# First phase of a Mamba-plus-MLP layer: masking, weighting and skip of the scores rearranged, normalisations moved to ScalarE, loops written out

## What was changed

In the first phase:

- Decay: a constant matrix with -32768 where the mask is zero is added to the exponent by a third matmul into `p_d` (through an identity), so the exponential gives zero there. The GpSimd product `mdt` (mask times dt) goes.
- Scores: four `scalar_tensor_tensor` of 128 columns on VectorE, one for each head, multiply the scores by dt and by the decay in place in PSUM. Before, two products of 512 columns did that.
- Skip: D times identity is made once (`skip`), and one addition of 512 columns on VectorE puts it on. Before, four `scalar_tensor_tensor` of 128 columns did that in every tile.
- The normalisation of the input (`normalise`) and that of the residual (`xhat`) go from VectorE to ScalarE.
- The copy `xb32` on VectorE goes: its readers read `cx` itself.

In both phases the hardware loops over blocks 1 and 2 are written out, and the semaphore increments that stood apart between two waits (`waits_apart`) go.

```diff
# TensorE, front
-                nc.tensor.matmul(p_d[:, :], after[:, :], flat(r_lo[:, :, :]), start=False, stop=True)\
+                nc.tensor.matmul(p_d[:, :], after[:, :], flat(r_lo[:, :, :]), start=False, stop=False)
+                nc.tensor.matmul(p_d[:, :].rearrange("p (h q) -> p h q", h=HEADS), ident_r[:, :], over_heads(below[:, :]), start=False,
+                                 stop=True)\
                     .then_inc(s["d_ps"].sem, 1)
-                t.wait_ge(s["xb_copied"].sem, s["xb_copied"].at(i, q + 1))
+                if q == 0:
+                    t.wait_ge(s["silu_made"].sem, s["silu_made"].at(i, 2))
...
-                    ins = nc.tensor.transpose(p_tr[:, n * P:(n + 1) * P], xb32[:, n, :], ident[:, :])
+                    ins = nc.tensor.transpose(p_tr[:, n * P:(n + 1) * P], xb_of(i, n, ORDER[q]), ident[:, :])
# ScalarE
+            def normalise(j):
+                a.wait_ge(s["ln_scale"].sem, s["ln_scale"].at(j))
+                for u in range(TILES):
...
+                        ins = nc.scalar.activation(xin[:, u, :], xin[:, u, :], ACT.Identity, scale=lz[:, 0, u:u + 1],
+                                                   bias=lz[:, 1, u:u + 1])
+                    ins.then_inc(s["normed"].sem, 1)
+            def residual(i, q):
...
+                nc.scalar.activation(xr[:, u, :], xr[:, u, :], ACT.Identity, scale=keep[:, u:u + 1],
+                                     bias=keep[:, TILES + u:TILES + u + 1]).then_inc(s["xhat"].sem, 1)
             def back(i, q):
+                residual(*((i, q) if q >= 0 else (i - 1, q + TILES)))
...
                 halves(i, 0)
+                normalise(i + 1)
                 evacuate(i, IN_AT[0][1:])
# GpSimd, prepare
-                nc.gpsimd.tensor_tensor(mdt[:, :, :], over_heads(upper[:, :]), per_head(dtv[:, hs]), ALU.mult)\
-                    .then_inc(s["mdt_made"].sem, 1)
# VectorE, front
-                nc.vector.tensor_tensor(flat(att32[:, :, :]), flat(dec[:, :, :]), flat(mdt[:, :, :]), ALU.mult)\
-                    .then_inc(s["t1"].sem, 1)
...
-                nc.vector.tensor_tensor(flat(att32[:, :, :]), p_s[:, :], flat(att32[:, :, :]), ALU.mult)\
-                    .then_inc(s["t2"].sem, 1)
-                v.wait_ge(s["t2"].sem, s["t2"].at(i, q + 1))
-                for h in range(HEADS):
-                    ins = nc.vector.scalar_tensor_tensor(out=att32[:, h, :], in0=ident[:, :], scalar=head_sb[:, 1, h:h + 1],
-                                                         in1=att32[:, h, :], op0=ALU.mult, op1=ALU.add)
-                ins.then_inc(s["att_made"].sem, 1)
+                for h in range(HEADS):
+                    cols = slice(h * P, (h + 1) * P)
+                    ins = nc.vector.scalar_tensor_tensor(out=p_s[:, cols], in0=p_s[:, cols],
+                                                         scalar=dtv[:, u * HEADS + h:u * HEADS + h + 1],
+                                                         in1=dec[:, h, :], op0=ALU.mult, op1=ALU.mult)
+                ins.then_inc(s["scored"].sem, 1)
...
+                nc.vector.tensor_tensor(flat(att32[:, :, :]), p_s[:, :], flat(skip[:, :, :]), ALU.add)\
+                    .then_inc(s["att_made"].sem, 1)
# every engine, both phases
-            with nc.vector.Fori(1, BLOCKS - 1) as i:
+            for i in range(1, BLOCKS - 1):
                 body(i, False, True)
```

More of the change, by code:

```diff
@@ L53 @@
 SEED = 2
+BELOW = -32768.0
 def is_last(j):
@@ L133, in state_space_phase @@
         xr = sb("xr", [P, TILES, D_MODEL])
-        xb32 = sb("xb32", [P, 2, P])
         b_hi, b_lo = sb("b_hi", [P, P], F32R), sb("b_lo", [P, P], F32R)
@@ L141, in state_space_phase @@
         ecs = sb("ecs", [P, HEADS, P])
-        mdt = sb("mdt", [P, HEADS, P])
+        below = sb("below", [P, P], F32R)
+        skip = sb("skip", [P, HEADS, P])
         att32 = sb("att32", [P, HEADS, P])
@@ L154, in state_space_phase @@
         ident, upper = sb("ident", [P, P]), sb("upper", [P, P])
-        after_f, ones_f = xb32[:, 0, :], xb32[:, 1, :]
+        after_f, ones_f, below_f = y32[:, 0, :], y32[:, 1, :], y32[:, 2, :]
         after, ones = sb("after", [P, P], F32R), sb("ones", [P, P], F32R)
+        ident_r = sb("ident_r", [P, P], F32R)
         first_w = xin[:, :, :].rearrange("p k (w c) -> p k w c", w=2)
@@ L185, in state_space_phase @@
         consts = sig("consts", 1, False)
-        mask_made = sig("mask_made", 1, False)
+        mask_made, skip_made = sig("mask_made", 1, False), sig("skip_made", 1, False)
         zeroed, win_scaled, wi_hi_made, wi_lo_made, wi_lo_pool, wo_hi_made, wo_lo_made, neg_a_made = (
@@ L191, in state_space_phase @@
         dve = {n: sig(n, per) for n, per in dict(
-            bn_made=TILES, mean_var=TILES, normed=TILES, zt_lo_made=TILES, tap=4 * CONV, hist=1,
-            dt_abs=1, dt_step=14, dt_tail=4, dt_ready=1, xb_copied=4, xb_lo_made=4, wd_made=4, xs_made=4,
-            t1=4, t2=4, att_made=4, s_lo_made=4, s_updated=4, y_gated=4, y_lo_made=4, xhat=4, h_made=4).items()}
+            bn_made=TILES, mean_var=TILES, zt_lo_made=TILES, tap=4 * CONV, hist=1,
+            dt_abs=1, dt_step=14, dt_tail=4, dt_ready=1, xb_lo_made=4, wd_made=4, xs_made=4,
+            scored=4, att_made=4, s_lo_made=4, s_updated=4, y_gated=4, y_lo_made=4, h_made=4).items()}
         act = {n: sig(n, per) for n, per in dict(
-            zt_hi_made=TILES, in_out=NG, silu_made=CONV, dt_exp=1, dec_made=4, ecs_made=4, c_hi_made=4, b_hi_made=4,
+            normed=TILES, xhat=4, zt_hi_made=TILES, in_out=NG, silu_made=CONV, dt_exp=1, dec_made=4, ecs_made=4, c_hi_made=4, b_hi_made=4,
             xb_hi_made=4, att_hi_made=4, cp_hi_made=4, xs_hi_made=4, s_hi_made=4, y_hi_made=4).items()}
         pool = {n: sig(n, per) for n, per in dict(
-            ln_step=11, ln_scale=1, r_made=4, mdt_made=4, c_lo_made=4, b_lo_made=4, att_lo_made=4, cp_made=4,
+            ln_step=11, ln_scale=1, r_made=4, c_lo_made=4, b_lo_made=4, att_lo_made=4, cp_made=4,
             cp_lo_made=4, xs_lo_made=4, s_decayed=4).items()}
@@ L203, in state_space_phase @@
         s = {**dve, **act, **pool, **pe}
-        passed_pool, passed_vector = (ctx.enter_context(nc.semaphore(n)) for n in ("passed_pool", "passed_vector"))
         block = ctx.enter_context(nc.Block())
@@ L224, in per_head, with xb_of @@
             return v.rearrange("p (h o) -> p h o", o=1).broadcast_to([P, HEADS, P])
+        def xb_of(i, n, u):
+            return cxs(i, n * BT + u * P, P)
         def over_heads(v):
@@ L290, in _ @@
             body(0, True, True)
-            with nc.sync.Fori(1, BLOCKS - 1) as i:
+            for i in range(1, BLOCKS - 1):
                 body(i, False, True)
@@ L311, in turn @@
                     if u == 2:
-                        t.wait_ge(s["t2"].sem, s["t2"].at(j - 1, 1))
+                        t.wait_ge(s["att_made"].sem, s["att_made"].at(j - 1, 1))
                     if u == 3:
@@ L362, in scores @@
                     t.wait_ge(s["b_lo_made"].sem, s["b_lo_made"].at(i, q + 1))
-                    t.wait_ge(s["t2"].sem, s["t2"].at(i, q))
+                    t.wait_ge(s["att_made"].sem, s["att_made"].at(i, q))
                     for n, (l, r) in enumerate(split_passes(b_hi, b_lo, c_hi, c_lo)):
@@ L462, in body @@
                     output(i, 0)
-            t.wait_ge(consts.sem, consts.at(0, 5))
+            t.wait_ge(consts.sem, consts.at(0, 7))
             turn(0)
@@ L471, in _ @@
             body(0, True, True)
-            with nc.tensor.Fori(1, BLOCKS - 1) as i:
+            for i in range(1, BLOCKS - 1):
                 body(i, False, True)
@@ L493, in turn @@
                                        .then_inc(s["zt_hi_made"].sem, 1)
+            def normalise(j):
+                a.wait_ge(s["ln_scale"].sem, s["ln_scale"].at(j))
+                for u in range(TILES):
+                    if is_last(j):
+                        ins = nc.scalar.activation(xin[:, u, :], xin[:, u, :], ACT.Copy, scale=lz[:, 0, u:u + 1])
+                    else:
+                        ins = nc.scalar.activation(xin[:, u, :], xin[:, u, :], ACT.Identity, scale=lz[:, 0, u:u + 1],
+                                                   bias=lz[:, 1, u:u + 1])
+                    ins.then_inc(s["normed"].sem, 1)
+            def residual(i, q):
+                u = ORDER[q]
+                keep = lnk[:, bass.ds(i * 2 * TILES, 2 * TILES)]
+                a.wait_ge(xr_in[u].sem, xr_in[u].at(i))
+                nc.scalar.activation(xr[:, u, :], xr[:, u, :], ACT.Identity, scale=keep[:, u:u + 1],
+                                     bias=keep[:, TILES + u:TILES + u + 1]).then_inc(s["xhat"].sem, 1)
             def evacuate(j, groups):
@@ L521, in prepare_b @@
                 a.wait_ge(s["sc_ps"].sem, s["sc_ps"].at(i, q))
-                a.wait_ge(s["xb_copied"].sem, s["xb_copied"].at(i, q + 1))
-                nc.scalar.copy(b_hi[:, :], xb32[:, 1, :]).then_inc(s["b_hi_made"].sem, 1)
+                if q == 0:
```

(73 more changed lines are left out.)

14 lines of the change are left out of this document (removed).

## The computation

```
def reference(x, ...):                      # x: 2 x 1024 x 512, float32
    x = x + layernorm(attn(layernorm(x)))   # attn: rmsnorm -> mamba2 -> + res -> rmsnorm -> gated MLP -> + res
    x = x + layernorm(ffn(layernorm(x)))    # ffn: linear + LoRA
    return x

# inside mamba2, per chunk of 128 positions and per head (4 heads):
zxbcdt = x @ w_in.T                         # z, xs, B, C, dt
xs, B, C = silu(causal_conv4(xs, B, C))
dt = softplus(dt + dt_bias); a = -exp(A_log) * dt; cs = cumsum(a)
Ldec = where(tril, exp(cs[q] - cs[k]), 0)
att  = einsum('qn,kn->qk', C, B) * Ldec     # then weighted by dt[k]
Y    = att @ (xs * dt) + C @ state * exp(cs) + D * xs
state = exp(cs[-1]) * state + sum(dec_end * B * xs * dt)
y    = (Y * silu(z)) @ w_out.T
```

## Baseline

| | |
|---|---|
| median of three runs | 980.92 us (980.35 to 981.48) |
| span of the profiled execution | 979.7 us, 11766 instructions |

### Profiler output for the unedited kernel

How to read it: one execution, slowest core, us unless ns; L and a number is a source line. 1 busy time by engine, 2 the same in 40 slices (tenths; PEclk the granted TensorE clock), 3 DMA queues, 4 the chain that set the end, 5 groups by cost and what they waited for, 6 DMA issues and landing times.

```text
span 979.7 us, 11766 instructions
## 1 busy us (share of the span) xinstructions
PE 831.3 (85%) x3576; PEld 665.1 (68%) x3576; DVE 625.3 (64%) x983; ACT 335.4 (34%) x577; POOL 475.6 (49%) x519
## 2 busy tenths in 40 slices
PE   0867976987797768698999899999899998999945
PEld 0645764766475646576888788888688886888834
DVE  6687999699789988355445664534745437543374
ACT  2244335424432553132334233333333332332200
POOL 6067647454655668032425554542745445444323
PEclk9976988898799877798999999999999999999977
DMA  6100020010001002493001010010100010000101
GB/s 237 44 1 1 14 73 12 33 65 21 21 21 65 22 22 76 143 365 126 12 1 43 3 63 23 22 33 32 64 16 27 11 54 31 13 11 23 54 0 43
DMA packets 29388, 47.51 MB, mean 48 GB/s; under 512 B 3104, under 2 KB 11296, under 8 KB 29344
## 3 DMA queue, kind: packets, MB, share of 16 engines
q1 hardware_dynamic: 29344, 46.97, 13.9%
HBM read 38.57 MB, written 8.39 MB: 48 GB/s over the span
## 4 chain that ended last, share of the span: by engine, by line
PE 47%; DVE 4%; SPq 3%; issue 2%; POOL 1%; DMA 1%; ACT 0%; POOLq 0%; DVEq 0%
PE p_u L1314 14%; PE p_m L1328 14%; PE p_g L1314 13%; PE p_f L1305 3%; SPq L1236 2%; SPq L1238 1%; DVE bn L1587 1%; DVE hr L1593 1%; DMA hz<-h_scratch 1%; PE p_f L1382 1%; PE p_x L1287 1%; PE p_x L1296 1%; POOL scl L1491 0%; POOL w_gu L1572 0%; DVE m L1695 0%
## 5 line engine op out<-in xcount | busy, mean ns | idle before, releaser
L1500 POOL TENSOR_TENSOR split_a<-w_gu,split_a 128x512 fp32r<-128x512 f32 x108 | 163.4, 1533 | 185.4 <-ACT split_a L1406 185.4
L1314 PE MATMUL p_g<-turned_hi,split_a 128*128 128x512 f32 (+1 forms) x448 | 153.9, 405 | 15.7 <-issue 9.7
L1314 PE MATMUL p_u<-turned_hi,split_a 128*128 128x512 f32 (+1 forms) x448 | 149.5, 395 | 6.3 <-DVE m L1695 6.3
L1695 DVE TENSOR_TENSOR m<-p_u,g 128x512 f32<-128x512 f32 x56 | 38.6, 690 | 147.9 <-PE p_u L1314 147.8
L1314 PEld LDWEIGHTS p_g<-turned_hi,split_a 128*128 128x128 f32 x448 | 85.8, 191 | 35.9 <-issue 11.9
L1444 ACT CAST m_hi<-m 128x512 fp32r<-128x512 f32 x56 | 34.8, 621 | 204.0 <-DVE m L1695 204.0
L1314 PEld LDWEIGHTS p_u<-turned_hi,split_a 128*128 128x128 f32 x448 | 85.2, 190 | 26.1 <-DVE m L1695 8.3
L341 PE MATMUL p_in<-turned_hi,split_a 128*128 128x512 f32 x160 | 69.6, 435 | 25.4 <-ACT raw L504 24.5
L1314 PE MATMUL p_g<-turned_lo,split_a 128*128 128x512 f32 (+1 forms) x224 | 88.7, 396 | 0.0
L1314 PE MATMUL p_u<-turned_lo,split_a 128*128 128x512 f32 (+1 forms) x224 | 88.2, 394 | 0.0
L1328 PE MATMUL p_m<-split_a,m_hi 128*128 128x512 f32 x224 | 87.3, 390 | 0.7 <-DVE split_b L1606 0.7
(11 more groups left out here) (244 smaller groups left out, 1831.9 us busy)
## 6 DMA issues: line engine op xcount, KB each, us to landing
xin<-x SPq DMA_DIRECT2D x8, 512.0 KB, 4.5
xr<-x SPq DMA_DIRECT2D x16, 256.0 KB, 2.6
h_scratch<-xr SPq DMA_DIRECT2D x16, 256.0 KB, 2.0
hr<-h_scratch SPq DMA_DIRECT2D x4, 1024.0 KB, 5.7
x<-x SPq DMA_DIRECT2D x8, 512.0 KB, 3.8
w_gu<-gate SPq DMA_DIRECT2D x7, 512.0 KB, 9.5
w_gu<-up SPq DMA_DIRECT2D x7, 512.0 KB, 10.2
w_dn<-down SPq DMA_DIRECT2D x7, 512.0 KB, 9.9
```

What stands on the lines that cost most here:

```text
L1314: ins = nc.tensor.matmul(bank[:, :], l[:, f % 2, k, which, :], zts(r, j, k * BT, BT), start=(n == 0), stop=(n == 3 * KD - 1))
L1500: ins = nc.gpsimd.tensor_tensor(gu_lo[:, f % 2, :, w, :], w_gu[:, :, w, cols], gu_hi[:, f % 2, :, w, :].bitcast(F32), ALU.subtract)
L1695: nc.vector.tensor_tensor(m32[:, :], p_u[:, :], g32[:, :], ALU.mult).then_inc(s["m_made"].sem, 1)
```

## Timing with the edit

The edit saved 5.4% of the run time.

The changed kernel takes 929.17 us (median of 4 runs, 926.07 to 930.47) against 981.2 us before (980.35 to 982.84). The ratio is 0.9461, with a 95% interval of 0.944 to 0.9482: 5.4% faster, or 52.9 us by this ratio on 981.2 us (the two medians differ by 52.0). What a part of the change is worth is worked out further down in the same way, from ratios on 981.2 us, since each run was timed beside the kernel before.

What follows compares the result with a forecast made beforehand. The prediction took VectorE to bound the first phase, with its skip also stopping TensorE through ScalarE. Some 75 us less VectorE work was to give 50 to 55 us, loops and increments some 4 more: 923 us, range 882 to 958.

Steps and rivals of the forecast that it cites:

- ScalarE waits for the skip and so stops TensorE: First phase: ScalarE waits 38.8 us for the skip; its copies freeing the projection's banks come late, so TensorE stands 24.5 us.
- VectorE sets the pace of the first phase by its amount of work: Between 55 and 405 us VectorE, busy 299.75 of 350 us, sets the pace; TensorE is busy 272.20.
- likely about 75: First phase: VectorE is left with 54 to 89 us less work, likely about 75.
- The sum of 111.5 us taken away: First phase, off VectorE: skip 43.3 us, score products 11.7 and 11.1, normalisations 17.2 and 16.4, copy 11.8.
- The scaled products in PSUM: First phase, VectorE: 64 added products of 128 columns, a quarter of 692 ns to 734 ns each, 11 to 47 us.
- the addition 11.1 as forecast: First phase, VectorE: an added addition of 512 columns out of PSUM, 16 times some 0.69 us, 11 us.
- about 0.6 us: First phase: ScalarE gains some 32 operations of this length, about 20 us in a queue busy 143 of 350 us.
- TensorE's added pass: First phase: TensorE gains 16 passes of some 0.42 us, 7 us.
- 50 to 55 in the first phase: Gain in us counted on there from VectorE's relief, as not all of the 75 us arrives.
- some 4 us more from the loops and the spare semaphore increments: Both phases: loops and spare semaphore increments add this to the first phase's 50 to 55 us.
- The rival, slower at about 995 us: Scaled products cost 734 ns, the tile chain holds the phase's length, ScalarE's 20 us delays TensorE's copies; slower: chance 0.07.

## Looking back

### Why the prediction was right in its sum, and where it was not

The main cause of the gain is the four skip operations in every tile. Before, they added D times the identity to the scores, 128 columns at a time, out of SBUF, and stood between the scores and the copy of their high half on ScalarE. With the old scores put back into the changed kernel it took 957.1 us against 929.2; with the old scores and no skip it took 935.8 us. By their ratios to the kernel before (0.9731, 0.9505, 0.9461) the skip operations are 22.2 of the 52.9 us, two fifths of the gain and its largest part. The rest: about 11.4 us from the semaphore increments between waits and 3.1 from the loops themselves, 5.3 from the normalisations, about 5 from the copy, and some 4 to 6 from the mask, the products and the added work of the scores. Each price is the difference of two ratios; by their intervals it is uncertain by some 2 to 4 us, so the last two are hardly clear of noise.

The way it works is a queue. One tile of the kernel before shows it (start, duration; in brackets the idle time before and what ended it): ScalarE stands until the four skip operations are done, its copy that frees a bank of the projection comes right behind, and TensorE goes on when that copy is done.

```profile
202.48 4.17 DVE L962 SCALAR_TENSOR_TENSOR att<-ident,head_sb,att 128x128 f32<-128x128 f32 x4
...
206.69 0.62 ACT L558 CAST att_hi<-att 128x512 fp32r<-128x512 f32 x1 [4.39 <-DVE att L962]
...
207.21 0.58 ACT L504 COPY raw<-p_in 128x512 f32<-128x512 f32 x1
...
207.84 0.80 PE L341 MATMUL p_in<-turned_hi,split_a 128*128 128x512 f32 x1 [4.47 <-ACT raw L504]
```

These are the median times in order, with ScalarE's wait for the finished scores and TensorE's wait for the projection's bank in the first phase of each profile:

| kernel | us | ratio to before | ScalarE for scores | TensorE for the bank | VectorE busy, first phase |
|---|---|---|---|---|---|
| before | 981.2 | 1 | 38.8 | 24.5 | 299.8 |
| before, loops written out | 980.7 | 0.9968 | 41.3 | 24.5 | 300.0 |
| before, loops written out, no increments | 967.8 | 0.9852 | 39.0 | 21.0 | 301.3 |
| changed, scores and normalisations as before | 963.7 | 0.9803 | 38.6 | 21.5 | 296.2 |
| changed, scores as before | 957.1 | 0.9731 | 40.1 | 18.6 | 256.3 |
| changed, scores as before, no skip | 935.8 | 0.9505 | 2.7 | 2.2 | 221.9 |
| changed, normalisations as before | 935.0 | 0.9515 | 10.0 | 4.7 | 262.2 |
| changed | 929.2 | 0.9461 | 10.8 | 6.0 | 222.2 |

All kernels that keep the skip operations have both waits long and take 957 us or more; all without them have both short and take 936 us or less. VectorE's load doesn't sort them: 262 us of it go with 935.0 us, and 256 us with 957.1 us. With the old scores, taking out the skip operations made the first phase 20.5 us shorter; 16.4 of these are idle time of TensorE, as much as its wait for the bank lost.

Point by point:

- That ScalarE waits for the skip and so stops TensorE: right. Both waits fell, from 38.8 to 10.8 and from 24.5 to 6.0 us.
- That VectorE sets the pace of the first phase by its amount of work: not borne out. With the two normalisations put back on it VectorE is busy 85% of the phase, as before the change, and the kernel takes 935.0 us against 981.2 before.
- The load taken off VectorE, "likely about 75": 77.6 us (299.75 to 222.15), in part by luck. The sum of 111.5 us taken away left out four operations of the input's normalisation with a row of their own (5.0 us), and VectorE's other work grew by 9.8 us. The scaled products in PSUM, bounded by 11 and 47 us, took 18.0, the addition 11.1 as forecast.
- The added operations on ScalarE, put at "about 0.6 us", take 0.80 to 0.81 us with scale and bias, so the normalisations cost it 24.4 us in the first phase, not 20. On balance this was no loss: with them on VectorE again the kernel is 5.3 us slower. The Trainium skill, "ScalarE: Activation LUTs", section "What ACT_TABLE_LOAD costs", has such an operation at 186 ns and 0.833 ns for each column, and about 93 ns more for each of scale and bias that is given per partition. For 512 columns that makes an estimate of 799 ns from this page's figures, and the trace, 800 to 819 ns for the residual's, agrees.
- TensorE's added pass: 0.43 us each against 0.42, some 7 us in all as forecast, and more than paid for: at a granted clock of 0.91 in place of 0.84 the projection's first pass fell from 446 to 398 ns, and TensorE's busy time to the end of the phase by 20.2 us.
- The step that failed is how the sum was divided: "50 to 55 in the first phase" for VectorE's relief and "some 4 us more from the loops and the spare semaphore increments". The relief (scores, normalisations, copy) is worth 38.4 us by the runs (0.9852 less 0.9461 of 981.2), and loops and increments 14.5 us. The profiles say the same of the first phase: the relief made it end 38.8 us earlier (at 357.83 in place of 396.66 us), the loops and increments 10.3 us (396.66 in place of 406.93). One term was too large by some 14 and the other too small by some 10. That the total of 923 us came near 929.17 is in part luck, as the two errors stand against each other.
- Behind the first of these lies that one rate was used for all of VectorE's work. Normalisations that put 40 us of work back on VectorE, off the path to the scores' high half, cost 5.3 us at the end; the old scores, with 34 us of work on that path, cost 26.5.
- The rival, slower at about 995 us, needed the scaled products in PSUM at 734 ns. They took 350 ns.

### What to carry to other kernels

Price a relief of a busy engine by where the work stands, not by its sum: look in the waits for the queue that stops for it, and for what stands behind that in the same queue. An operation on such a path that reads two SBUF tensors beside a busy GpSimd is a good one to try first: here one operand was made a PSUM one, and the skip was folded into one addition. And look at what stands between two dependent instructions: in two groups of VectorE instructions a lone increment between waits was 0.11 us of idle time each, and taking the increments out of both phases was worth 11.4 us.

### What the runs showed of the hardware that was not expected

The same kind of VectorE instruction, 128 by 128 float32, kept its time with a PSUM operand and lost it with two from SBUF. The view of one line gives the durations in ns (least, median, greatest). The skip operation before, out of SBUF:

```profile
L962 DVE SCALAR_TENSOR_TENSOR att<-ident,head_sb,att x64: 338/533/1374, 71.2 to 388.7; 128x128 f32<-128x128 f32 x64
```

The scaled product after, on PSUM:

```profile
L957 DVE SCALAR_TENSOR_TENSOR p_s<-p_s,dtv,dec x64: 347/349/359, 63.3 to 339.4; 128x128 f32<-128x128 f32 x64
```

At their least times the two are alike. The timeline before shows what stretched the first (start, duration):

```profile
201.85 1.29 POOL L757 TENSOR_TENSOR xs_lo<-xs,xs_hi 128x512 fp32r<-128x512 f32 x1 [3.91 <-ACT xs_hi L554]
...
202.48 4.17 DVE L962 SCALAR_TENSOR_TENSOR att<-ident,head_sb,att 128x128 f32<-128x128 f32 x4
...
203.10 1.31 POOL L761 TENSOR_TENSOR cp_lo<-cp,cp_hi 128x512 fp32r<-128x512 f32 x1
...
204.37 1.08 POOL L729 TENSOR_TENSOR r_hi<-upper,a_hi 128x512 fp32r<-128x512 f32 x1
205.42 1.08 POOL L730 TENSOR_TENSOR r_lo<-upper,a_lo 128x512 fp32r<-128x512 f32 x1
```

The four skip operations take 4.17 us, over a microsecond each, while GpSimd goes from one product to the next, and end 0.15 us after the last of them. In another tile GpSimd stands idle for most of their time, and the four take 1.32 us:

```profile
180.49 1.62 POOL L755 TENSOR_TENSOR cp<-cx,ecs 128x512 f32<-128x512 f32 x1 [8.95 <-ACT ecs L549]
...
181.73 1.32 DVE L962 SCALAR_TENSOR_TENSOR att<-ident,head_sb,att 128x128 f32<-128x128 f32 x4
...
183.14 1.27 POOL L757 TENSOR_TENSOR xs_lo<-xs,xs_hi 128x512 fp32r<-128x512 f32 x1 [1.03 <-ACT xs_hi L554]
```

After the change the four scaled products of a tile take 1.13 us even where GpSimd is busy throughout:

```profile
337.77 1.29 POOL L779 TENSOR_TENSOR xs_lo<-xs,xs_hi 128x512 fp32r<-128x512 f32 x1 [0.24 <-ACT xs_hi L576]
...
338.58 1.13 DVE L957 SCALAR_TENSOR_TENSOR p_s<-p_s,dtv,dec 128x128 f32<-128x128 f32 x4 [1.54 <-PE p_s L364]
...
339.02 1.30 POOL L783 TENSOR_TENSOR cp_lo<-cp,cp_hi 128x512 fp32r<-128x512 f32 x1
```

The Trainium skill, "SBUF — State Buffer", section "Who interferes with whom", says that a VectorE instruction with two SBUF inputs contends with a GpSimd instruction that reads SBUF, and that one with at most one SBUF input outside the two-port modes does not. The trace agrees: 338 to 1374 ns out of SBUF, 347 to 359 ns with PSUM. At the least time the 64 operations would have made 21.6 us (64 times 338 ns), where their mean of 734 ns makes 47.0. How much of the 22.2 us that the skip operations cost at the end hangs on this holding back, and how much on the operations at their bare length, no run tells apart.
